# Inverse roots spread over the partitions as ones times a two-part diagonal, and the sums of squares taken in the step's own second product

## The edit

Pool now makes, beside the inverse root, its high part (a copy to fp32r) and its low part, and multiplies the identity matrix with each, which gives two sets of four diagonal 128 x 128 blocks. TensorE spreads them with two products of an all-ones matrix, 512 columns each, instead of four fp32 products of a broadcast column with the identity. The sums of squares of chunk i are taken behind block 4 of the second product in step i itself, their mean by VectorE late in that step, and the spread stands behind block 3 of the next step's first product. Steps 2 and 3 and the last ones have their own places. Two buffers of the first stage are moved so that the diagonals and the ones can take their place, and the second stage's start is one unit later.

```diff
@@ buffers
+        w0s = keep("w0s", [P, DK, 2, D], F32R)
+        diag = nc.alloc_sbuf_tensor_at("diag", [P, 2, TPC, P], F32R, offset=w0_offset)
+        fold = keep("fold", [P, P])
+        ones_all = nc.alloc_sbuf_tensor_at("ones_all", [P, P], F32R, offset=fold_offset)
@@ first stage
-                        if is_last and c == CPB - 1 and u in (0, 2, 3):
+                        if is_last and c == CPB - 1 and u in (0, 2, 4):
@@ Pool
+        def invert(m, o):
+            n = NJ * m + o + 1
+            pool.wait_ge(mean_ready, n)
+            pool.tensor_tensor(rms_inv[:, :], mean_sq[:, :], minus_half4[:, :], ALU.pow).then_inc(rms_ready, 1)
+            pool.wait_ge(rms_ready, n)
+            wait(pool, r_spread, n - 1)
+            pool.tensor_copy(rms_hi[:, :], rms_inv[:, :]).then_inc(rms_hi_ready, 1)
+            pool.wait_ge(rms_hi_ready, n)
+            pool.tensor_tensor(rms_lo[:, :], rms_inv[:, :], rms_hi[:, :].bitcast(F32), ALU.subtract)\
+                .then_inc(rms_lo_ready, 1)
+            unit = ident[:, :].unsqueeze(1).to_broadcast([P, TPC, P])
+            pool.tensor_tensor(diag[:, 0, :, :], unit, rms_hi[:, :].bitcast(F32).unsqueeze(2).to_broadcast([P, TPC, P]),
+                               ALU.mult).then_inc(diag_ready, 1)
+            pool.wait_ge(rms_lo_ready, n)
+            pool.tensor_tensor(diag[:, 1, :, :], unit, rms_lo[:, :].unsqueeze(2).to_broadcast([P, TPC, P]),
+                               ALU.mult).then_inc(diag_ready, 1)
@@ Pool, step
-            if there(m, o, 1) and i > 1:
-                pool.wait_ge(mean_ready, i)
-                pool.tensor_tensor(rms_inv[:, :], mean_sq[:, :], minus_half4[:, :], ALU.pow).then_inc(rms_ready, 1)
+            if i in (2, 3):
+                invert(m, o - 1)
...
+            if i > 2 and there(m, o, 0):
+                invert(m, o)
@@ VectorE, step
-            if there(m, o, 1) and i > 1:
+            if i in (2, 3):
                 find_mean(m, o - 1)
...
                 for h in range(2, HK):
                     scale(m, o - 1, h)
                     split(m, o - 1, h - 2)
+                    if h == 6 and i > 2 and there(m, o, 0):
+                        find_mean(m, o)
@@ TensorE, spread_rms
-            pe.wait_ge(rms_ready, i + 1)
             wait(pe, z_ready, i * HK)
-            for t in range(TPC):
-                last = pe.matmul(r_ps[:, t * P:(t + 1) * P], rms_inv[:, t:t + 1].to_broadcast([P, P]), ident[:, :],
-                                 start=True, stop=True)
+            for half in range(2):
+                pe.wait_ge(diag_ready, 2 * i + half + 1)
+                last = pe.matmul(r_ps[:, :], ones_all[:, :], diag[:, half, :, :].rearrange("p t n -> p (t n)"),
+                                 start=(half == 0), stop=(half == 1))
@@ TensorE, first product of a step
-                    if i > 1 and h == (6 if i == 2 else 1):
+                    if i in (2, 3) and h == (6 if i == 2 else 1):
                         sum_squares(m, o - 1)
-                    if i > 2 and h == 5:
+                    if i > 2 and h == (7 if i == 3 else 3):
                         spread_rms(m, o - 1)
@@ TensorE, second product of a step
+                    if i > 2 and h == 4:
+                        sum_squares(m, o)
@@ TensorE, last products
                     if h == 2:
-                        sum_squares(m, o - 1)
-                spread_rms(m, o - 1)
+                        spread_rms(m, o - 1)
```

More of the change, by code:

```diff
@@ L97, in build @@
         w1_raw = nc.alloc_sbuf_tensor_at("w1_raw", [P, DK, H], F32, offset=sum_offset)
+        w0_offset = nc.sbuf_base
+        w0s = keep("w0s", [P, DK, 2, D], F32R)
+        diag = nc.alloc_sbuf_tensor_at("diag", [P, 2, TPC, P], F32R, offset=w0_offset)
+        fold_offset = nc.sbuf_base
+        fold = keep("fold", [P, P])
+        ones_all = nc.alloc_sbuf_tensor_at("ones_all", [P, P], F32R, offset=fold_offset)
         third_offset = nc.sbuf_base
@@ L157, in aggregate @@
         g[k] for k in ("adj_rows", "adj_nodes", "x_rows", "x_pairs", "agg_scratch", "x1_scratch"))
-    ident, psum, at, w1s, w2s, x1, x1_rows, sum_rows, agg_raw, agg, agg_rows, third = (
-        g[k] for k in ("ident", "psum", "at", "w1s", "w2s", "x1", "x1_rows", "sum_rows", "agg_raw", "agg", "agg_rows", "third"))
+    ident, psum, at, w1s, w2s, x1, x1_rows, sum_rows, agg_raw, agg, agg_rows, third, w0s, fold = (
+        g[k] for k in ("ident", "psum", "at", "w1s", "w2s", "x1", "x1_rows", "sum_rows", "agg_raw", "agg", "agg_rows", "third",
+                          "w0s", "fold"))
     b1_sb, rms_sb, agg_stored, agg_here, w_ready, w1_raw, w2_raw, w_in, w_hi = (
@@ L179, in aggregate @@
         unit_lo = sb("unit_lo", [P, RING, UT * CH], F32R)
-        w0s = sb("w0s", [P, DK, 2, D], F32R)
-        fold = sb("fold", [P, P])
         bias = sb("bias", [P, D])
@@ L766, in body @@
                             wait_lo(pool, b, LU + (NJ - 1) * UPC + 4)
+                            pool.wait_ge(y_ready, B * NT)
                             next(rest)
@@ L1110, in dense @@
                        "agg_stored", "agg_here", "w_ready", "w_in", "w_hi"))
+    diag, ones_all = g["diag"], g["ones_all"]
     NC = B * NJ
@@ L1125, in dense @@
     mean_sq = in_at("mean_sq", [P, TPC], 7.625 + 0 / 64)
+    rms_hi = in_at("rms_hi", [P, TPC], 7.75 + 4 / 64, F32R)
+    rms_lo = in_at("rms_lo", [P, TPC], 7.75 + 5 / 64)
     rms_inv = in_at("rms_inv", [P, TPC], 7.625 + 1 / 64)
@@ L1150, in dense @@
     rms_ready = sem("rms_ready")
+    rms_hi_ready = sem("rms_hi_ready")
+    rms_lo_ready = sem("rms_lo_ready")
+    diag_ready = sem("diag_ready")
     r_spread = sem("r_spread")
@@ L1303, in gpsimd_part @@
         pool.memset(ones[:, :], 1.0).then_inc(ones_set, 1)
+        pool.memset(ones_all[:, :].bitcast(F32), 1.0).then_inc(ones_set, 1)
         pool.memset(minus_half4[:, :], -0.5).then_inc(ones_set, 1)
         pool.memset(ln_eps4[:, :], LN_EPS).then_inc(ones_set, 1)
-        pool.wait_ge(ones_set, 3)
+        pool.wait_ge(ones_set, 4)
+        def invert(m, o):
[14 more added lines that the diff above has]
+                               ALU.mult).then_inc(diag_ready, 1)
         def add_square(m, o, h):
@@ L1338, in step @@
                         .then_inc(x1_biased, 1)
+            if i > 2 and there(m, o, 0):
+                invert(m, o)
         step(0, 0)
-        pool.wait_ge(mean_ready, 1)
-        pool.tensor_tensor(rms_inv[:, :], mean_sq[:, :], minus_half4[:, :], ALU.pow).then_inc(rms_ready, 1)
+        invert(0, 0)
         yield
@@ L1594, in tensor_part @@
         yield
-        pe.wait_ge(ones_set, 3)
+        pe.wait_ge(ones_set, 4)
         sum_squares(0, 0)
```

## What the kernel has to compute

```python
# layer 0: x = layernorm(x + adj_norm @ (x @ weight) + bias)
agg = epsilon * x + adj @ x
h = agg @ W1 + b1                                   # 256 -> 1024
h = h * rsqrt(mean(h * h, axis=-1) + 1e-6) * rms_w  # the root mean square, one per node
h = silu(h)
out = h @ W2 + b2                                   # 1024 -> 256
x = layernorm(x + out)
```

## The kernel as it stood

| what | value |
|---|---|
| median of 3 runs | 2356.78 us (2355.45 to 2357.06) |
| the profiled execution | 2356.9 us, span 2355.1 us |
| PE busy in the span | 2275.8 us (97%) |
| VectorE, ScalarE, Pool busy in the span | 81%, 68%, 47% |
| granted TensorE clock over 1500 to 2300 us | 1.00 of full |
| PE, DVE, ACT, POOL busy in 2000 to 2025 us of 25 us | 25.00, 23.89, 21.34, 17.15 us |
| one step of the dense stage, first product to first product | 24.1 us (2000.99 to 2025.10) |

### One profiled run, no edit

How to read it: one execution, slowest core, us unless ns; L and a number is a source line. 1 busy time by engine, 2 the same in 40 slices (tenths; PEclk the granted TensorE clock), 3 DMA queues, 4 the chain that set the end, 5 groups by cost and what they waited for, 6 DMA issues and landing times.

```text
span 2355.1 us, 32508 instructions
## 1 busy us (share of the span) xinstructions
PE 2275.8 (97%) x11094; PEld 1918.6 (81%) x11094; DVE 1910.0 (81%) x2906; ACT 1610.1 (68%) x2624; POOL 1098.7 (47%) x814
## 2 busy tenths in 40 slices
PE   2799999999999999999999999999999999999997
PEld 2688888888888888888888888878888888888886
DVE  5687878878778777788687787667999999999998
ACT  5568557657656756756756854467888888888884
POOL 1242433433434334243243243347767677676764
PEclk8899999999999999999999999999999999999999
DMA  9669769858957966975975971111212212121221
GB/s 212 143 158 220 185 143 209 202 137 195 223 125 189 231 141 160 234 162 141 237 166 137 232 166 41 63 65 46 79 57 70 66 56 80 54 81 55 76 59 55
DMA packets 170662, 315.20 MB, mean 134 GB/s; under 512 B 30464, under 2 KB 81152, under 8 KB 163328
## 3 DMA queue, kind: packets, MB, share of 16 engines
q1 hardware_dynamic: 165888, 296.34, 53.0%
q10 hardware_dynamic: 4608, 16.78, 1.9%
HBM read 262.68 MB, written 50.33 MB: 133 GB/s over the span
## 4 chain that ended last, share of the span: by engine, by line
PE 91%; DVE 2%; DMA 2%; ACT 2%; POOL 1%; SPq 1%; issue 1%; POOLq 0%; DVEq 0%; ACTq 0%
PE bank L1074 39%; PE bank L1084 19%; PE bank L1533 9%; PE bank L1514 5%; PE bank L1516 5%; PE bank L1515 5%; PE bank L1535 5%; PE bank L1043 3%; PE bank L1049 1%; PE bank L1496 1%; PE bank L1486 1%; DMA sum_rows<-adj 1%; DMA x_rows<-adj 1%; SPq L395 1%; DVE out L1451 1%
## 5 line engine op out<-in xcount | busy, mean ns | idle before, releaser
L1074 PE MATMUL bank<-unit_hi,feat 128*128 128x512 f32 x4096 | 1021.7, 392 | 22.2 <-ACT unit_hi L579 22.2
L1074 PEld LDWEIGHTS bank<-unit_hi,feat 128*128 128x128 f32 x4096 | 769.9, 189 | 182.4 <-ACT unit_hi L579 18.7
L579 ACT CAST unit_hi<-at 128x1024 fp32r<-128x1024 f32 x512 | 535.1, 1048 | 393.4 <-PE bank L1084 392.5
L821 DVE TENSOR_TENSOR unit_lo<-at,unit_hi 128x1024 fp32r<-128x1024 f32 x368 | 482.9, 1321 | 231.9 <-ACT unit_hi L579 230.5
L718 POOL TENSOR_TENSOR unit_lo<-at,unit_hi 128x1024 fp32r<-128x1024 f32 x144 | 356.2, 2473 | 670.9 <-ACT unit_hi L579 670.9
L1084 PE MATMUL bank<-unit_lo,feat 128*128 128x512 f32 x2048 | 549.8, 390 | 0.4 <-POOL unit_lo L718 0.4
L1084 PEld LDWEIGHTS bank<-unit_lo,feat 128*128 128x128 f32 x2048 | 386.4, 189 | 81.6 <-POOL unit_lo L718 0.8
L1533 PE MATMUL bank<-w2s,s_hi 128*128 128x512 f32 x960 | 340.0, 398 | 0.0
L1312 POOL TENSOR_TENSOR sum_sq<-sum_sq,sq 128x512 f32<-128x512 f32 x224 | 295.2, 1318 | 73.0 <-ACT sq L1261 29.6
L1535 PE MATMUL bank<-w2s,s_lo 128*128 128x256 f32 x960 | 269.5, 281 | 0.0
L1272 ACT ACTIVATE hid<-bank,b_sb 128x512 f32<-128x512 f32 x256 | 175.9, 688 | 77.3 <-PE bank L1516 77.2
(11 more groups left out here) (103 smaller groups left out, 2703.5 us busy)
## 6 DMA issues: line engine op xcount, KB each, us to landing
sum_rows<-adj SPq DMA_DIRECT2D x404, 256.0 KB, 5.1
x_rows<-adj SPq DMA_DIRECT2D x152, 256.0 KB, 7.2
third<-adj SPq DMA_DIRECT2D x148, 256.0 KB, 6.5
feat_x<-x SPq DMA_DIRECT2D x256, 64.0 KB, 4.6
third<-x SPq DMA_DIRECT2D x512, 32.0 KB, 3.5
x_scratch<-x SPq DMA_DIRECT2D x32, 512.0 KB, 6.3
agg_scratch<-agg_rows ACTq DMA_DIRECT2D x32, 512.0 KB, 6.4
agg_raw<-agg_scratch SPq DMA_DIRECT2D x32, 512.0 KB, 3.8
```

The costliest lines, as they stand in the source:

```text
L579: act.copy(ring_view(unit_hi, b, c, u), at_unit(b, c, u)).then_inc(hi_ready, 1)
L821: dve.tensor_tensor(ring_view(unit_lo, b, c, u), at_unit(b, c, u), ring_view(unit_hi, b, c, u).bitcast(F32), ALU.subtract).then_inc(dve_lo, 1)
L1074: pe.matmul(outs[ob], feat[:, t, part_of, ob * P:(ob + 1) * P], hi[:, tt, :], start=(t == 0 and part_of == 0), stop=False)
```

## A guess before measuring

TensorE, without gaps in the dense stage, would save 13.5 us (2343 us), but VectorE close behind might pass only some 3; counting half, 7 us, gave 2350 us, between 2341 and 2364.

## Measured

New time over old: 1.0046, so close to no change.

The changed kernel took 2366.26 us (median of 5 runs, 2365.30 to 2368.36) against 2356.78 us before (five runs, 2353.95 to 2357.15). The ratio is 1.0046 with a 95% interval of 1.0035 to 1.0057: 9.5 us slower.

What follows compares the result with a forecast made beforehand.

Steps and rivals of the forecast that it cites:

- TensorE's saving: Dense stage, spread of the roots: two 512-column products take 0.46 us instead of 0.90, saving 0.44 us a step, 13.5 over 31.
- half of the saving, 7 us: Dense-stage steps: the part of TensorE's 13.5 us expected to come through, between all of it and some 3 us.
- a pace of its own of about 24.0 us: VectorE, dense stage: busy 23.89 of 25 us; if it sets the pace, only 0.1 us a step comes through.
- VectorE's normalizations take turns with Pool's additions: Dense stage: four normalizations take 5.70 us, as long as four Pool additions; Pool starting these at another moment may help.
- The path from the mean to the second diagonal: Pool's new work each step: three tiny operations of 1.0 us and two 512-column ones of 1.4, 5.8 us estimated.
- a wait of some tenths: TensorE at the spread: it wants the diagonal 5.4 us into the next step, Pool needs 5.8 us from the mean.
- The loop through Pool: Pool's normalization factors and VectorE's late mean: the loop closes in about 23.4 us, just inside the step.
- The forecast's slower case: Pool's broadcast products or tiny operations take 1 us more, loop closes at 24.4 us, 30 steps lose 0.3: 2366 us.
- the forecast of 1.0 us for each small operation: Pool's path from mean to diagonal: each tiny operation, two of them new, was put at about 1.0 us.

## Review

### Why the prediction was wrong

The main cause of the outcome (2366.26 us against 2356.78) is Pool's two multiplications that make the diagonals, because of where they stand. With the split of the roots and the diagonals made only for the first chunk, and TensorE's work unchanged, the kernel took 2343.69 us, 22.6 less.

In the quiet steps they run while VectorE makes the last split of a chunk (the subtraction that gives the low part of an activated block, with both inputs in SBUF), and the two engines take turns: the split took 1.38 us where it had taken 0.69. The step is then 24.18 us, and TensorE, whose own work had become shorter, waits. With the diagonals held back until that split is done, and nothing else changed, the split took 0.69 us, the step 23.50 us and the kernel 2347.77 us, 18.5 less. TensorE then had no gap (400.00 us busy of 400).

This agrees with the Trainium skill, SBUF — State Buffer, section "Who interferes with whom", which says that "A DVE instruction with two SBUF inputs contends with a GpSimd instruction that reads SBUF", that the port pair which the two share is locked by one of them, and that the order of issue decides who is blocked. The rows agree on both counts: Pool's diagonal ran from 2009.46 to 2010.50, and the split, ready at 2009.67, ended at 2011.05, while VectorE's scaling and adding up, with one input in PSUM, kept their 0.67 and 0.41 us beside Pool.

The prediction was 2350 us, so it missed by 16 us, and the profiles place them: it counted on about 7 us less over the steps, and the 25 quiet ones took 1.7 more; and the start of the stage, which it did not count, took 7.3 more.

Point by point:

- TensorE's saving, forecast at 0.44 us a step, was there. The spread's slot went from 0.90 to 0.45 us. With the old spread in the new order of work the step was 23.96 us, with the new one undisturbed 23.50: 0.46 us. A further 0.15 us comes from the new order alone (24.11 to 23.96), where the prediction counted none. It lies in the first product, 11.21 us before and 11.04 with the sums of squares taken elsewhere; why its products then start closer together was not settled.
- The step that failed: "I count on half of the saving, 7 us". It rested on VectorE's list being "not made shorter", with a pace of its own of about 24.0 us that might improve. The list was made longer, by Pool. The prediction saw that VectorE's normalizations take turns with Pool's additions (they still take 5.70 us for four), but did not carry this over to the splits, which Pool's new work would meet. That term, 0.69 us a step, is larger than TensorE's whole saving. VectorE had no pace of 24.0 us by itself either: left alone it keeps up with 23.50, though it is busy for 96% of the time.
- The order of work was judged too harshly. The path from the mean to the second diagonal was put at 5.8 us and took 4.5 (2007.46 to 2011.94), so the diagonal was there 1.2 us before TensorE's spread at 2013.17, where a wait of some tenths had been forecast. The loop through Pool did not set the pace: in the changed kernel Pool waits 0.75 us for the mean and 0.92 us for the variances each step, and with almost a microsecond more of waiting put into that path the kernel became faster. The forecast's slower case gave 2366 us, the time that was measured, but through operations on Pool that take longer and a loop that closes too late; neither happened, so that number was right by luck. With the diagonals in the old places, ahead of Pool's normalization factors, such a wait did appear (1.26 us a step, 2398.47 us).
- The start was left out of the sum. From VectorE's first mean to the adding up of chunk 3 the changed kernel takes 138.69 us against 131.38. Without diagonals for the chunks after the first it is 133.19, 5.5 less; but 1.5 of these stood in that profile before the first diagonal was left out, so 4.0 of the 7.3 us are Pool's work on the diagonals. Holding the diagonals back from the fourth chunk on gave 1.3 of them back (137.39 us): these are turns with the split. The other 2.7 belong to the diagonals of the second and third chunk, which took their undisturbed 1.04 us each, beside no split. What remains for them is that they stand ahead of Pool's seven additions of the third chunk: these begin 4.7 us behind the second chunk's mean, without the later diagonals 2.1, and take 11.5 us instead of 10.7; one step on VectorE waits 0.57 us for the spread and 0.58 us for the normalization factors. No run moved these diagonals by themselves, so the way the 2.7 us arise is read from the timelines and not tested. The first spread's place one unit later accounts for 1.3 to 1.7 us by the timelines; in the times (2365.75 us with it moved back in the changed kernel, 2356.87 with it moved alone in the kernel before) neither is clear of the noise. The rest of the 7.3, some 1.6 to 2 us, stays open.

### What to carry to other kernels

Work that is taken off the busiest engine and given to Pool is not free because Pool has idle time: look in the timeline for what VectorE does in the very microseconds where it will run. In these traces an operation of VectorE with both inputs in SBUF, or one that already alternates with Pool, was held; one that reads a PSUM bank was not. Where Pool has slack, one wait that moves its work behind such an operation can be worth more than the change itself: here 18.5 us, which turned 2366.26 us into 2347.77, against 2356.78 before.

And a stage of many equal steps has a start, in which lists that later have slack have none: 7.3 of the 9 us were lost before the fourth chunk's outputs were added up, where a sum per step does not look.

### What the runs showed of the hardware that was not expected

- A multiplication on Pool with both inputs spread by a stride of zero (identity times a column, 128x512) took 1.04 us undisturbed, an addition of two full operands of that size 1.29 to 1.30 us. The prediction had put the first at 1.4.
- The small operations on Pool differ widely: on 128x4 the subtraction took 0.20 us and the copy to fp32r 0.19, the power 1.02. The copy took 0.68 us where a split of VectorE was under way. The addition for the variances took 1.09 us in the quiet step shown, beside VectorE's split of the aggregated rows (2016.77 to 2017.96), and 0.20 near the end of the stage, where VectorE ran a scaling or nothing beside it. So the forecast of 1.0 us for each small operation was right for the power alone.
- In the quiet steps another split, the first one behind the normalizations, takes 1.31 to 1.32 us instead of 0.68 in every kernel here, when Pool has an addition running. It is part of the time of the kernel before.
- The four normalizations, with one input tensor in SBUF, take 5.70 us beside Pool's additions. The last four of the changed kernel, with Pool idle, took 1.38 us in all:

```profile
2357.79 1.38 DVE L1482 TENSOR_SCALAR out<-out,mv,rstd 128x256 f32<-128x256 f32 x4 [1.41 <-POOL rstd L1357]
```

So VectorE gives up 4.3 us a step there, before and after the change. No run moved Pool's additions away from them, so what this would be worth is not shown.
